# Order and size of the first transfers in a fused attention and expert layer: all tokens in one transfer

### What is the reference?

```python
mod = (_silu(c) @ wmod).reshape(B, 6, 1, -1)
sa, ca, ga, sb, cb, gb = ...          # shift, scale, gate of the two halves
h = layernorm(x) * (1 + ca) + sa
x = x + ga * attention(h, Wqkv, Wout) # softmax over all 512 tokens of the batch entry
h = layernorm(x) * (1 + cb) + sb
x = x + gb * experts(h)               # top 8 of 64, silu(gate) * up, down
```

### What does the change do?

The tokens of all four tiles come in one transfer of whole rows, issued first on SyncE's queue, with the shift weights next; the scale weights stay on ScalarE's queue. The scale columns are computed and copied before the shift columns. VectorE takes the statistics of tiles 1 and 2 before it normalises tile 0, and the variances of tiles 1 to 3 are handed to GpSimd together. ScalarE copies the own tokens to the buffer that the residual reads. One of the 14 warming matmuls ahead of the columns is left out, and 2 are put in front of the transposes of the own tile.

```diff
@@ -45,7 +45,7 @@
 SHIFT_A, SCALE_A, GATE_A, SHIFT_B, SCALE_B, GATE_B = range(MODS)
 ALL_HEADS = range(GH)
 EARLY_HEADS, LATE_HEADS = ALL_HEADS[:3], ALL_HEADS[3:]
-WARM, WARM_QUERY = 14, 5
+WARM, WARM_COLUMNS, WARM_QUERY = 13, 2, 5
 COL = 64
 
 
@@ -139,8 +139,8 @@
         wvo = [sb(attn, f"wvo{i}", [P, 2, PAIR]) for i in range(2)]
         mix = sb(attn, "mix", [P, DC, GH * P])
         setup = ExitStack()
-        x_rest = sb(setup, "x_rest", [P, KT - 1, DIM])
-        sb(setup, "pad", [P, 2 * GH * SEQ - (KT - 1) * DIM])
+        x_all = sb(setup, "x_all", [P, KT, DIM])
+        sb(setup, "pad", [P, 2 * GH * SEQ - KT * DIM])
         xn = sb(setup, "xn", [P, KT, DIM])
         wmod_scale_a = sb(setup, "wmod_scale_a", [P, 1, DC, DIM])
         wmod_shift_a = sb(setup, "wmod_shift_a", [P, 1, DC, DIM])
@@ -203,8 +203,7 @@
         tail_bank = (logit_bank, gate_bank[0])
 
 
-        cond_loaded, x_own_loaded = sem("cond_loaded"), sem("x_own_loaded")
-        x_mid_loaded, x_last_loaded = sem("x_mid_loaded"), sem("x_last_loaded")
+        cond_loaded, x_loaded, x_own_kept = sem("cond_loaded"), sem("x_loaded"), sem("x_own_kept")
         wmod_gate_loaded, zeros_ready = sem("wmod_gate_loaded"), sem("zeros_ready")
         wmod_scale_loaded, wmod_shift_loaded = sem("wmod_scale_loaded"), sem("wmod_shift_loaded")
         wmod_b_loaded, router_loaded = sem("wmod_b_loaded"), sem("router_loaded")
@@ -360,11 +359,8 @@
             def load_wmod(dst, first, last, loaded):
                 sp.dma_start(dst.rearrange("p m c d -> p m (c d)"), wmod_in[first:last + 1].rearrange("m p n -> p m n")).then_inc(loaded, 16)
 
-            sp.dma_start(x_own[:], x_in[:, 0:DIM]).then_inc(x_own_loaded, 16)
+            sp.dma_start(x_all[:].rearrange("p t d -> p (t d)"), x_in).then_inc(x_loaded, 16)
             load_wmod(wmod_shift_a[:], SHIFT_A, SHIFT_A, wmod_shift_loaded)
-            sp.dma_start(x_rest[:, 0:KT - 2, :].rearrange("p t d -> p (t d)"),
-                         x_in[:, DIM:(KT - 1) * DIM]).then_inc(x_mid_loaded, 16)
-            sp.dma_start(x_rest[:, KT - 2, :], x_in[:, (KT - 1) * DIM:KT * DIM]).then_inc(x_last_loaded, 16)
             for c in range(DC):
                 load_wq_half(c)
             load_wk(0)
@@ -444,8 +440,7 @@
                                     pattern=[[-1, P]], channel_multiplier=1).then_inc(ident_ready, 1)
             pool.wait_ge(half_ready, 1)
             layernorm_rstd(0, 1, 1)
-            layernorm_rstd(1, KT - 1, 2)
-            layernorm_rstd(KT - 1, KT, 3)
+            layernorm_rstd(1, KT, 2)
             pool.wait_ge(xn_hi_done, 1)
             nc.gpsimd.tensor_tensor(xn_lo[:], xn[:], xn_hi[:].bitcast(F32), ALU.subtract).then_inc(xn_lo_done, 1)
             for j in range(GH):
@@ -567,17 +562,19 @@
             nc.scalar.activation(probe[:, 1:2], cond[:, 0:1], ACT.Exp)
 
 
-            act.wait_ge(shift_a_ready, 1)
-            nc.scalar.activation(cols_a[:, 0:DC, :], column_view(shift_bank, 1), ACT.Copy).then_inc(cols_a_done, 1)
             act.wait_ge(one_ready, 1)
             act.wait_ge(scale_a_ready, 1)
             nc.scalar.activation(cols_a[:, DC:2 * DC, :], column_view(scale_bank, 1), ACT.Identity,
                                  bias=one_col[:, 0:1]).then_inc(cols_a_done, 1)
+            act.wait_ge(shift_a_ready, 1)
+            nc.scalar.activation(cols_a[:, 0:DC, :], column_view(shift_bank, 1), ACT.Copy).then_inc(cols_a_done, 1)
             act.wait_ge(cols_a_done, 2)
             for c in range(DC):
                 act.wait_ge(xt_own_ready, c + 1)
                 nc.scalar.activation(h_own[:, c, :], bank[c][:, 0:P], ACT.Identity, scale=cols_a[:, DC + c, 0:1],
                                      bias=cols_a[:, c, 0:1]).then_inc(h_own_done, 1)
+            act.wait_ge(x_loaded, 16)
+            nc.scalar.activation(x_own[:], x_all[:, 0, :], ACT.Copy).then_inc(x_own_kept, 1)
             q_copy(0)
             for c in range(DC):
                 act.wait_ge(xt_ready, c + 1)
@@ -637,7 +634,7 @@
 
             act.wait_ge(eps_ready, 1)
             nc.scalar.activation(std[:, 0:1], eps_col[:], ACT.Sqrt)
-            act.wait_ge(aggr_done, 4)
+            act.wait_ge(aggr_done, 3)
             nc.scalar.activation(std[:, 1:2], mean_var[:, KT, 1:2], ACT.Sqrt, bias=eps_col[:, 0:1]).then_inc(std_done, 1)
 
             act.wait_ge(cols_b_done, 2)
@@ -771,22 +768,15 @@
             nc.vector.memset(h_own[:, 0, :], 0.0).then_inc(zeros_ready, 1)
 
 
-            dve.wait_ge(x_own_loaded, 16)
-            own, own_norm = lambda t: x_own[:], lambda t: xn[:, t, :]
-            rest = lambda t: x_rest[:, t - 1, :]
-            token_stats(0, 1, own)
+            dve.wait_ge(x_loaded, 16)
+            tokens, normal = lambda t: x_all[:, t, :], lambda t: xn[:, t, :]
+            token_stats(0, 1, tokens)
             token_variance(0, 1, 1)
-
-            normalise(0, 1, 1, own, own_norm)
-            dve.wait_ge(x_mid_loaded, 16)
-            token_stats(1, KT - 1, rest)
-            token_variance(1, KT - 1, 2)
-
-            dve.wait_ge(x_last_loaded, 16)
-            token_stats(KT - 1, KT, rest)
-            token_variance(KT - 1, KT, 3)
-            normalise(1, KT - 1, 2, rest, own_norm)
-            normalise(KT - 1, KT, 3, rest, own_norm)
+            token_stats(1, KT - 1, tokens)
+            normalise(0, 1, 1, tokens, normal)
+            token_stats(KT - 1, KT, tokens)
+            token_variance(1, KT, 2)
+            normalise(1, KT, 2, tokens, normal)
 
             for c in range(DC):
                 dve.wait_ge(keys_hi_done, c + 1)
@@ -838,7 +828,7 @@
             dve.wait_ge(std_done, 1)
             nc.vector.reciprocal(rstd[:, KT:KT + 1], std[:, 1:2]).then_inc(rstd_done, 1)
             dve.wait_ge(x1_done, 1)
-            normalise(KT, KT + 1, 4, lambda t: x1[:], lambda t: xn2[:])
+            normalise(KT, KT + 1, 3, lambda t: x1[:], lambda t: xn2[:])
             dve.wait_ge(cols_b_ready, 1)
             both = column_view(head_bank, 2)
             nc.vector.tensor_copy(cols_b[:, 0:DC, :], both[:, 0:DC, :]).then_inc(cols_b_done, 1)
@@ -1094,6 +1084,7 @@
             def residual():
 
                 pe.wait_ge(rows_copied, 1)
+                pe.wait_ge(x_own_kept, 1)
                 nc.tensor.matmul(out_bank[:, 0:DIM], ident[:], x_own[:], start=True, stop=False)
 
 
@@ -1102,9 +1093,11 @@
             for _ in range(WARM):
                 nc.tensor.matmul(bank[0][:, 0:P], h_own[:, 0, :], h_own[:, 0, :], start=True, stop=True)
             pe.wait_ge(silu_c_done, 1)
+            columns(scale_bank, wmod_scale_a, 1, wmod_scale_loaded, scale_a_ready)
             columns(shift_bank, wmod_shift_a, 1, wmod_shift_loaded, shift_a_ready)
-            columns(scale_bank, wmod_scale_a, 1, wmod_scale_loaded, scale_a_ready)
             pe.wait_ge(ident_ready, 1)
+            for _ in range(WARM_COLUMNS):
+                nc.tensor.matmul(bank[4][:, 0:P], ident[:], ident[:], start=True, stop=True)
             pe.wait_ge(xn_done, 1)
             for c in range(DC):
                 nc.tensor.transpose(bank[c][:, 0:P], xn[:, 0, c * P:(c + 1) * P], ident[:]).then_inc(xt_own_ready, 1)
```

### Where does the old version spend its time?

The page is one execution under the profiler, slowest core; times in us unless marked ns, Lnnn a source line. Parts: engine busy times, 40 slices in busy tenths (PEclk is TensorE's granted clock), DMA queues, the critical chain, the costliest instruction groups (busy, mean ns, idle before and its releaser), DMA issues.

```text
span 156.3 us, 3289 instructions; the slowest of 8 cores (155.0 to 156.3 us)
## 1 busy us (share of the span) xinstructions
PE 151.9 (97%) x967; PEld 140.2 (90%) x967; DVE 96.3 (62%) x218; ACT 94.1 (60%) x168; POOL 65.8 (42%) x51
## 2 busy tenths in 40 slices
PE   6998999999999999999999999999999999999994
PEld 6998988898998989988898898999999999999993
DVE  0345455982057620577259946699999999972241
ACT  3534655569285695856687165996888767722220
POOL 2111093399999599999999100000000000009000
PEclk9999999999999999999999999999999999999999
DMA  2889999999995000599996009999999100000001
GB/s 52 186 301 340 333 333 331 321 327 333 333 341 216 10 2 0 180 237 285 285 363 233 0 7 241 283 313 311 336 334 341 67 0 0 0 4 0 0 0 34
DMA packets 8336, 29.76 MB, mean 190 GB/s; under 512 B 1024, under 2 KB 1664, under 8 KB 7808
## 3 DMA queue, kind: packets, MB, share of 16 engines
q1 hardware_dynamic: 8032, 29.30, 58.6%
q10 hardware_dynamic: 288, 0.26, 0.8%
HBM read 29.43 MB, written 0.13 MB: 189 GB/s over the span
## 4 chain that ended last, share of the span: by engine, by line
PE 90%; DMA 5%; SPq 1%; issue 1%; ACT 0%; DVE 0%; DVEq 0%; ACTq 0%
PE bank L1191 7%; PE bank L1192 7%; PE bank L1200 7%; DMA wqk<-wqk 5%; PE bank L932 5%; PE bank L930 5%; PE bank L984 5%; PE bank L931 5%; PE bank L1035 5%; PE bank L1034 5%; PE bank L1041 5%; PE bank L1015 4%; PE bank L1233 4%; PE bank L1057 3%; PE bank L958 3%; PE bank L1213 3%
## 5 line engine op out<-in xcount | busy, mean ns | idle before, releaser
L476 POOL TENSOR_TENSOR down<-down,gates 128x768 f32<-128x768 f32 x2 | 3.6, 1832 | 54.2 <-PE bank L1200 54.2
L701 DVE TENSOR_TENSOR gu_lo<-gu,we_hi 128x768 fp32r<-128x768 f32 x24 | 25.8, 1087 | 0.0
L547 ACT ACTIVATE we_hi<-gu 128x768 fp32r<-128x768 f32 x32 | 25.3, 847 | 0.0
L1191 PE MATMUL bank<-we_hi,h_hi 128*128 128x384 f32 x64 | 23.3, 364 | 0.0
L1192 PE MATMUL bank<-gu_lo,h_hi 128*128 128x384 f32 x64 | 21.6, 338 | 0.0
L886 DVE SCALAR_TENSOR_TENSOR hidden<-bank,routing,silu_g 128x96 f32<-128x96 f32 x64 | 15.7, 309 | 7.4 <-PE bank L1200 6.4
L406 POOL TENSOR_TENSOR probs<-probs,row_inv 128x512 f32<-128x512 f32 x16 | 16.3, 1041 | 4.7 <-DVE row_inv L724 4.6
L1200 PE MATMUL bank<-we_hi,h_lo 128*128 128x384 f32 x64 | 16.4, 338 | 0.0
L502 ACT ACTIVATE probs<-bank,neg_max 128x512 f32<-128x512 f32 x16 | 11.0, 689 | 7.6 <-DVE neg_max L719 7.6
L728 DVE TENSOR_TENSOR pt_lo<-bank,pt_hi 128x512 fp32r<-128x512 f32 x16 | 10.8, 688 | 7.5 <-ACT pt_hi L510 7.4
L428 POOL TENSOR_TENSOR gu_lo<-gu,we_hi 128x768 fp32r<-128x768 f32 x8 | 14.5, 1842 | 0.0
(11 more groups left out here) (143 smaller groups left out, 349.0 us busy)
## 6 DMA issues: line engine op xcount, KB each, us to landing
gu<-experts SPq DMA_DIRECT2D x16, 768.0 KB, 13.8
down<-experts SPq DMA_DIRECT2D x16, 384.0 KB, 14.3
wvo<-wvo SPq DMA_DIRECT2D x4, 1024.0 KB, 9.5
wqk<-wqk SPq DMA_DIRECT2D x7, 512.0 KB, 9.3
wmod_b<-wmod SPq DMA_DIRECT2D x1, 768.0 KB, 9.1
wqk<-wqk SPq DMA_DIRECT2D x2, 256.0 KB, 8.0
wmod_shift_a<-wmod SPq DMA_DIRECT2D x1, 256.0 KB, 5.8
wmod_scale_a<-wmod ACTq DMA_DIRECT2D x1, 256.0 KB, 6.3
```

Source lines behind the costliest of these rows:

```text
L547: nc.scalar.activation(we_hi[n % EARLY][:, part, :], gu[n % PLACES][:, part, :], ACT.Copy).then_inc(we_hi_done[part], 1)
L701: nc.vector.tensor_tensor(gu_lo[n % PLACES][:, part, :], gu[n % PLACES][:, part, :], we_hi[n % EARLY][:, part, :].bitcast(F32), ALU.subtra ...
L1191: nc.tensor.matmul(bank_cols, h2_hi[:, c, :], we_hi[n % EARLY][:, part, cols], start=(c == 0), stop=False)
```

### What were the times without the change?

| | before |
|---|---|
| median of 3 runs | 157.89 us (157.88 to 158.21) |
| the profiled execution | 158.07 us |
| its span, slowest core | 156.3 us (cores 155.0 to 156.3) |
| PE busy | 151.9 us, 97% |
| DVE, ACT, POOL busy | 96.3, 94.1, 65.8 us |
| landing of own tokens, 128 KB | 2.8 us after its issue |
| landing of shift weights, 256 KB | 5.8 us after its issue |
| landing of scale weights, 256 KB | 6.3 us after its issue |
| landing of tiles 1 and 2, 256 KB | 7.5 us after its issue |
| landing of a half of the query weights, 256 KB | 8.0 us after its issue (median of two) |

### What happened to the run time?

New time over old: 1.0294, so slower.

| | before | after |
|---|---|---|
| median | 157.88 us (7 runs, 157.55 to 158.21) | 162.59 us (7 runs, 161.56 to 163.45) |
| after / before | | 1.0294, 95% interval 1.0265 to 1.0323: slower |
| the profiled execution | 158.07 us | 162.34 us |
| its span, slowest core | 156.3 us | 160.8 us |
| cores below full clock | 3 of 272 (34 executions, beside the experiments) | 26 of 56 (7 executions) |

The spans and clocks differ from core to core as follows (the profiled execution after: core, span, mean granted clock of TensorE).

What follows compares the result with a forecast made beforehand. TensorE alone bounds the slowest cores from 14.1 us, so the query-key product's start counts: on core 4, 8.15 + 0.45 + 5.0 = 13.6 us, 0.5 us sooner. Predicted 157.4 us, range 156.6 to 158.3.

Steps and rivals of the forecast that it cites:

- TensorE's start of the query-key product sets the end: From 14.1 us on, slowest cores are bound by TensorE alone; the change is worth the shift of L984's start.
- the sum: Core 4, start of the query-key product: 8.15 + 0.45 + 5.0 = 13.6 us, 0.5 us sooner.
- computing the scale columns first takes 0.91 us out from behind the wait for the shift weights: Core 4, from shift landing to L984: scale columns' 0.91 us come out of 5.94 us, leaving about 5.0 us.
- the shift weights land 0.3 to 0.6 us later behind 512 KB: Shift weights stand behind 512 KB of tokens instead of 128 KB; the extra 384 KB cost 0.3 to 0.6 us.
- the tokens land near 6 us and the own tile is ready near 8.6 us: Own tile, with two more statistics (0.2 to 0.4 us), is ready under the 9.5 us at which TensorE needs it.
- the query weights land sooner, which core 5 needs: Core 5's chain: same bytes ahead, two issues fewer (about 0.9 us of queue); query weights land 0.5 us sooner.
- The named way to the slower side: Tokens share engines with scale weights, land only at 8.4 us; L984 starts 0.5 us later, 158.4 us; chance of slower 0.25.

### Why was the prediction wrong?

The main cause of the outcome is TensorE's clock. The change leaves TensorE with less work and a longer wait (1.65 us in the mean of the cores instead of 0.53 us) between its warming matmuls and the first columns. On three or four of the eight cores in each execution the clock then drops to its lower level for about 3.5 to 6.8 us (mean clocks of 0.989 and 0.979) of the stretch in which everything hangs on TensorE. Fallen cores had a mean span of 160.2 us, the others of the same executions 156.7 us, and the time is that of the slowest core. With 7 warming matmuls put back into the changed kernel and nothing else altered, no core fell and the kernel took 160.0 instead of 162.6 us. With 5 warming matmuls taken from the kernel before, whose transfers stayed as they were, it took 160.8 instead of 158.0 us, with one to five fallen cores in each execution.

What the ratios attribute: 1.0294 for the change and 1.0122 with the added matmuls leave 1.7%, 2.7 us, for the clock. The clock's part is rather more than that, as the first columns started 0.6 us later in the trace with the added matmuls; the spans of fallen cores and others differ by 3.5 us. The rest of the 4.7 us is also seen in the cores that kept their clock, 156.9 us in the mean of the profiled execution against 155.6 us before. Of these 1.3 us, 0.4 are a later start of the first columns, 0.4 a longer way from there to the query-key product (the two matmuls ahead of the transposes take 0.5 us, and one core no longer waits for its query weights), and 0.46 lie behind the start of that product. Of the last, 0.36 us are a VectorE reciprocal in the second layernorm that starts 0.54 us instead of 0.18 us after ScalarE's root, near 94 us. It does so on every core of every traced kernel with the tokens in one transfer, and on none with three transfers. Why it does is open.

Point by point:

- That TensorE's start of the query-key product sets the end: right but for 0.46 us. It started 4.7 us later on core 0 after (17.91 against 13.23 us), and that core's span grew by 5.1 us. What follows the start grew from 142.28 to 142.74 us in the mean, which the sum had at nothing.
- That computing the scale columns first takes 0.91 us out from behind the wait for the shift weights: this step failed, and it carried the forecast. It was read from a row in which TensorE waited for the shift weights and then not for the scale weights. But that second group could not have shown a wait: the scale weights had landed during the first. Both transfers are issued at 1.5 us, and on every core before the scale weights landed 0.1 to 0.6 us after the shift weights (5.95 and 5.61 us from issue in the mean). Both groups are needed, so whichever comes first, the work starts when its weights are there and nothing is gained. The kernel before with the swap alone measured 1.0013 of the time before (0.9988 to 1.0039). Core 4, for which the sum was made, kept its clock, and from its first columns to the query-key product it took 6.43 us (7.53 to 13.96 us), against 5.94 us before: 0.5 us more, where the sum had 0.9 us less.
- That the shift weights land 0.3 to 0.6 us later behind 512 KB: right in the mean of the cores, 0.49 us, with luck in it: single cores moved by -1.0 to +1.2 us between the two executions, and with the transfer side of the change alone the mean moved by 0.1 us in one trace and 0.4 us in another. The scale weights on the other queue came 0.36 us later as well. The first columns started 0.65 us later.
- That the tokens land near 6 us and the own tile is ready near 8.6 us: right on core 0 (8.23 + 0.41 = 8.64 us), and it was not what TensorE waited for. The condition, 1 KB on ScalarE's queue, now landed with the tokens: 5.5 us after its issue instead of 2.5 us on core 0. The page "DMA: Bandwidth & Descriptors" of the Trainium skill, section "Issuing engines are not separate DMA queues", says that transfers issued by different engines run on the same 16 DMA engines and interleave. The rows agree: 5.5 us for 1 KB beside 5.3 us for 512 KB.
- That the query weights land sooner, which core 5 needs: right in direction. After, no core in the traces read waits for them.
- The 2 matmuls ahead of the transposes were in the diff and not in the sum: 0.5 us on the path.
- The clock was not considered at all, and this is the step that made the kernel slower: the sum had nothing for a longer wait, and it cost 2.7 to 3.5 us. The rows of before had it at 1.00 everywhere, and a wait of 1.36 us on core 4 had done no harm, so nothing seemed to hang on the length of that wait. A warming loop ahead of a wait is itself a sign that something does.
- The named way to the slower side, a late token landing with 158.4 us, is about what the change costs where the clock holds: the kernel with the transfer side alone had one such execution, 158.43 us. That is luck, as the mechanism was another one: in its trace the query-key product starts at 13.37 us in the mean, as before (13.34 us), and the time is lost behind that start.

With 9 warming matmuls in the kernel before, three cores took 0.23 us for each of the 18 passes, and 1.9 instead of 1.1 us for the columns after them: TensorE began at the lower level and had not left it. The page "TensorE: Matmul & The Clock Gate" of the Trainium skill, section "What's actually happening", says that the throttled state is the default and that activity releases it. The runs agree.

What stays open is why one core falls and another does not. The length of the wait does not sort them. In the profiled execution after, core 7 waited 2.45 us and kept its clock, core 5 waited 1.05 us and lost it. With the swap alone the mean wait was 0.88 us and no core of 80 fell; with the transfer side alone it was 0.65 us in one trace and 0.64 us in another, and 8 of 48 cores fell. Taken one by one, the swapped columns and the missing warming matmul brought no core down in 80 each. Together, with the two matmuls ahead of the transposes, they did so in 4 of 4 executions on one chip and in 0 of 1 on another; the kernel before fell in 1 of 5 on that first chip. The transfer side of the change alone, with VectorE's new sequence and ScalarE's copy, did it in 5 of 6 executions on two chips; its parts were not run one by one. What is shown is that more warming work ahead of the columns removes the falls while the traffic stays, and that less of it brings them while the traffic stays. Whether the missing work or the longer wait does it was not told apart.

### What carries over to other kernels?

Before changing what comes first, look at every transfer that the next work needs, not only at the one for which a wait is shown: a group that starts without a wait behind another says nothing of when its data came. Where TensorE is kept busy by dummy work up to a landing, the landing and the dummy work belong together; a landing later by half a microsecond, with one warming matmul less, cost 3 us through the clock here. With eight cores and the slowest one counting, a loss that hits one core in eight is the whole loss.

### What did the runs show of the hardware?

- TensorE starts at the lower clock level while the granted clock in the profile reads 1.00. In the kernel before with 9 warming matmuls three cores stayed at the half rate until 13.5 to 14.5 us with a mean of 1.000 in the list.
- A fall cost 3.1 us between the first columns and the first query product (6.72 us on a fallen core, 3.64 us on another of the same execution).
- The fall need not come in the wait or right behind it: on a core with the transfer side of the change alone TensorE waited 1.15 us up to 8.69 us, ran 16 passes at full rate, and was at half rate from about 10.6 us on.
- A transfer of 1 KB on its own queue took 5.5 us beside 512 KB on another, against 2.5 us beside 128 KB. It was needed ahead of the first columns and landed at 6.6 us on core 0, 1.5 us before the scale weights, so it did not set their start.
